# Two attentions on one core: the first takes its tiles in pairs, the second spreads its maxima another way

## The diff under test

In the first attention TensorE takes two tiles a step: the scores of both (at one step with two groups of maxima between them), then groups of maxima, then the products of two earlier tiles. The exponentials get a fourth buffer. TensorE's program for all batches is written out, without a loop; the other engines keep theirs. The first scores of a batch wait for one half of the shifted queries at a time.

In the second attention the transposes of `mx` stand behind the scores of tile 1 instead of tile 0, and the spread behind those of tile 2; `mx` has two buffers, and starts as the maximum of tiles 0 and 1 instead of a copy. The spread multiplies the identity by the reduced maxima on VectorE (`diag`) and then takes ones times `diag`, two matmuls in plain float32, in place of small ones with high and low parts. The low part of the next queries moves from VectorE to GpSimd, the high part on ScalarE to the start of a step; SyncE issues the next queries ahead of the context rows.

```diff
...
-        mx, mb = sb("mx", [P, HQ]), sb("mb", [P, HQ])
-        mcol, mh, ml = sb("mcol", [P, FT]), sb("mh", [P, FT], F32R), sb("ml", [P, FT], F32R)
-        identr = sb("identr", [P, P], F32R)
+        mx, mb = two("mx", [P, HQ]), sb("mb", [P, HQ])
+        mcol, diag = sb("mcol", [P, FT]), sb("diag", [P, HQ])
...
                 for i in range(2):
+                    load_next(2 * u + 3 + i, 1 - i)
                     refill(2 * u + 2 + i, i)
-                    load_next(2 * u + 3 + i, 1 - i)
+            load_next(B - 1, 1)
             refill(B - 2, 0)
-            load_next(B - 1, 1)
             refill(B - 1, 1)
             sp.wait_ge(stored, 16 * B)
...
-                        use = 2 * j + half + (2 if j >= 2 else 0)
+                        use = 2 * j + half + (2 if j >= 3 else 0)
                         r = (USES * i + use) % RING
                         if use < 4:
                             if from_(b, 1):
                                 pe.wait_ge(s_scaled, SC * b - 3 + use)
-                        elif use in (8, 9):
+                        elif use in (10, 11):
                             if from_(b, 1):
-                                pe.wait_ge(mb_ready, 2 * (b - 1) + use - 7)
+                                pe.wait_ge(mb_ready, 2 * (b - 1) + use - 9)
                         else:
-                            pe.wait_ge(s_scaled, SC * b + (use - 4 if use < 8 else use - 6) + 1)
+                            pe.wait_ge(s_scaled, SC * b + (use - 4 if use < 10 else use - 6) + 1)
...
-                        mm = pe.transpose(tb[:, (q - lo) * P:(q - lo + 1) * P], mx[:, q * P:(q + 1) * P], g.ident[:, :])
+                        mm = pe.transpose(tb[:, (q - lo) * P:(q - lo + 1) * P], mx[1 - i][:, q * P:(q + 1) * P], g.ident[:, :])
                     mm.then_inc(mT_ready, 1)
                 def spread():
-                    pe.wait_ge(m_split, b)
+                    pe.wait_ge(diag_ready, b)
                     for half in range(2):
                         if front:
-                            pe.wait_ge(s_scaled, SC * b + half + 1)
-                        r = (USES * i + 4 + half) % RING
-                        for q in range(3 * half, 4 + 3 * half):
-
-                            lo, hi = max(q * P, half * HALF), min((q + 1) * P, (half + 1) * HALF)
-                            for m in (mh, ml):
-                                mm = pe.matmul(ring[r][:, lo - half * HALF:hi - half * HALF],
-                                               m[:, q:q + 1].broadcast_to([P, P]), identr[:, lo - q * P:hi - q * P],
-                                               start=(m is mh), stop=(m is ml), skip_group_check=True)
-                        mm.then_inc(mb_psum, 1)
+                            pe.wait_ge(s_scaled, SC * b + half + 3)
+                        pe.matmul(ring[(USES * i + 6 + half) % RING][:, 0:HALF], g.ones[:, :],
+                                  diag[:, half * HALF:(half + 1) * HALF], start=True, stop=True).then_inc(mb_psum, 1)
...
                 for j in range(NK):
                     if front:
                         scores(j)
-                    if back and j == 0:
+                    if back and j == 1:
                         maxima(0)
                     if end and j < LAG:
                         for t in ((NK - LAG - 1 + j,) if j < LAG - 1 else (NK - 2, NK - 1)):
                             output(b - 2, t, i)
-                    if back and j == 0:
+                    if back and j == 1:
                         maxima(1)
-                    if back and j == 1:
+                    if back and j == 2:
                         spread()
...
-            dve.tensor_copy(identr[:, :], g.ident[:, :]).then_inc(one_set, 1)
-            dve.wait_ge(one_set, 3)
-
-            def low_q(b, i):
-                dve.wait_ge(q_high, b + 1)
-                dve.tensor_tensor(Ql[i][:, :], Q[:, :], Qh[i][:, :], ALU.subtract).then_inc(q_split, 1)
+            def reduced(b, k):
+                lo, hi = TI[k]
+                dve.wait_ge(mT_ready, 2 * (b - 1) + k + 1)
+                dve.tensor_reduce(mcol[:, lo:hi], tb[:, 0:(hi - lo) * P].rearrange("p (a n) -> p a n", n=P),
+                                  X, ALU.max).then_inc(mT_taken, 1)
             def step(b, pair, i, front, nxt, back, end):
...
-                            r = (USES * i + 2 * j + half + (2 if j >= 2 else 0)) % RING
+                            r = (USES * i + 2 * j + half + (2 if j >= 3 else 0)) % RING
                             dve.wait_ge(s_ready, SC * b + 2 * j + half + 1)
                             rk = g.rk[0:n, b, j, 8 * half:8 * half + 8]
                             dve.tensor_tensor(
                                 S[i][0:n, j, half * HALF:(half + 1) * HALF].rearrange("p (h q) -> p h q", h=8),
                                 ring[r][0:n, 0:HALF].rearrange("p (h q) -> p h q", h=8),
                                 rk.unsqueeze(2).broadcast_to([n, 8, NQ]), ALU.mult).then_inc(s_scaled, 1)
-                    if back and j == 0:
-
-                        for k, (lo, hi) in enumerate(TI):
-                            dve.wait_ge(mT_ready, 2 * (b - 1) + k + 1)
-                            dve.tensor_reduce(mcol[:, lo:hi],
-                                              tb[:, 0:(hi - lo) * P].rearrange("p (a n) -> p a n", n=P),
-                                              X, ALU.max).then_inc(mT_taken, 1)
+                    if back and j == 1:
+                        reduced(b, 0)
+                    if front and j == 1:
+                        dve.wait_ge(s_scaled, SC * b + 4)
+                        dve.tensor_tensor(mx[i][:, :], S[i][:, 0, :], S[i][:, 1, :], ALU.max).then_inc(mx_ready, 2)
+                    if back and j == 1:
+                        reduced(b, 1)
                         dve.wait_ge(mT_taken, 2 * b)
                         if from_(b, 2):
                             dve.wait_ge(mb_psum, 2 * (b - 1))
-                        dve.tensor_copy(mh[:, :], mcol[:, :]).then_inc(m_high, 1)
-                        dve.wait_ge(m_high, b)
-                        dve.tensor_tensor(ml[:, :], mcol[:, :], mh[:, :], ALU.subtract).then_inc(m_split, 1)
-                    if front:
-
+                        dve.tensor_tensor(diag[:, :].rearrange("p (a n) -> p a n", a=FT),
+                                          mcol[:, :].unsqueeze(2).broadcast_to([P, FT, P]),
+                                          g.ident[:, :].unsqueeze(1).broadcast_to([P, FT, P]), ALU.mult).then_inc(diag_ready, 1)
+                    if front and j >= 2:
                         dve.wait_ge(s_scaled, SC * b + 2 * j + 2)
-                        if j == 0:
-                            dve.tensor_copy(mx[:, :], S[i][:, 0, :]).then_inc(mx_ready, 1)
-                        else:
-                            dve.wait_ge(mx_ready, NK * b + j)
-                            dve.tensor_tensor(mx[0:n, :], mx[0:n, :], S[i][0:n, j, :], ALU.max).then_inc(mx_ready, 1)
-                    if nxt and j == NK - 3:
-                        low_q(b + 1, 1 - i)
-            low_q(0, 0)
+                        dve.wait_ge(mx_ready, NK * b + j)
+                        dve.tensor_tensor(mx[i][0:n, :], mx[i][0:n, :], S[i][0:n, j, :], ALU.max).then_inc(mx_ready, 1)
             s = steps(step)
...
+            def low_q(b, i):
+                pool.wait_ge(q_high, b + 1)
+                pool.tensor_tensor(Ql[i][:, :], Q[:, :], Qh[i][:, :], ALU.subtract).then_inc(q_split, 1)
+
             def step(b, pair, i, front, nxt, back, end):
+                if nxt:
+                    low_q(b + 1, 1 - i)
...
                 act.wait_ge(q_in, 16 * b + 16)
+                if from_(b, 2):
+                    act.wait_ge(s_ready, SC * (b - 1))
                 act.activation(Qh[i][:, :], Q[:, :], ACT.Copy).then_inc(q_high, 1)
             def step(b, pair, i, front, nxt, back, end):
+                if nxt:
+                    high_q(b + 1, 1 - i)
                 if back:
                     if from_(b, 2):
                         act.wait_ge(shifted, NK * (b - 1))
                     for half in range(2):
-                        r = (USES * i + 4 + half) % RING
+                        r = (USES * i + 6 + half) % RING
                         act.wait_ge(mb_psum, 2 * (b - 1) + half + 1)
...
-                    if nxt and j == AT - 2:
-                        high_q(b + 1, 1 - i)
             high_q(0, 0)
...
     CHUNKS = [(0, CHUNK), (CHUNK, 2 * CHUNK), (2 * CHUNK, SEQ0)]
-    PRE = {1: (0,), 2: (1, 2), 3: (3,), 4: (4, 5), 5: (6,), 6: (7, 8), 7: (9,), 8: (10, 11)}
+    BETWEEN = {6: (6, 7)}
+    BEHIND = {0: (0, 1), 2: (2, 3), 4: (4, 5), 8: (10, 11)}
+    LAST = {6: (8, 9)}
...
-        pr = sb("pr", [P, 3, 2, HALF])
+        pr = sb("pr", [P, 4, 2, HALF])
...
             def prob(h, j):
-                return pr[:, j % 3, h // 8, (h % 8) * NQ:(h % 8 + 1) * NQ]
```

(55 more changed lines are left out.)

## What the kernel has to compute

```python
# first attention (head width 16): the last 16 context rows go another way
s = einsum('bhqd,bhkd->bhqk', ln(q), ln(k)) * 16 ** -0.5      # 1484 keys
ctx = einsum('bhqk,bhkd->bhqd', softmax(s, -1), v)
# second attention (head width 128)
s = einsum('bqhd,bkhd->bhqk', rmsnorm(q, gq), rmsnorm(k, gk)) / sqrt(128)   # 1500 keys
out = einsum('bhqk,bkhd->bqhd', softmax(s, -1), v)
```

## The kernel as it stood

| | before |
|---|---|
| time, median of three | 2623.57 us |
| profiled execution: its own time, its span | 2625.33 us, 2623.6 us |
| granted TensorE clock, mean of the span | 0.903 |
| busy in the span: PE, DVE, ACT, POOL | 2223.8, 1781.6, 1187.0, 1236.7 us |
| first to last score product of the first attention | 913.6 to 1390.8 us |
| first to last product with the context in the second attention | 1773.8 to 2450.3 us |
| subtractions on POOL in the second attention (L1150) | 192, mean 2762 ns |
| exponentials in the first attention (L1398) | 384, mean 544 ns |
| running maximum on DVE in the second attention (L1130) | 176, mean 1630 ns |
| scaling on DVE in the second attention (L1106) | 384, mean 612 ns |

### One profiled run, no edit

How to read it: one execution, slowest core, us unless ns; L and a number is a source line. 1 busy time by engine, 2 the same in 40 slices (tenths; PEclk the granted TensorE clock), 3 DMA queues, 4 the chain that set the end, 5 groups by cost and what they waited for, 6 DMA issues and landing times. The chain is left out here.

```text
span 2623.6 us, 47067 instructions
## 1 busy us (share of the span) xinstructions
PE 2223.8 (85%) x16760; PEld 1749.7 (67%) x16760; DVE 1781.6 (68%) x2275; ACT 1187.0 (45%) x2007; POOL 1236.7 (47%) x988
## 2 busy tenths in 40 slices
PE   6999999999954599999996776958898989898675
PEld 4887888787832476666674343448888888888543
DVE  5878888888855465555552336968888888887057
ACT  5888888888820154445451123513232323233202
POOL 5666666666510243333330211318686868687300
PEclk9999999999976599999998687979898989899887
DMA  3232323232213133222220622241121212120500
GB/s 99 111 143 109 142 109 142 109 139 113 120 54 86 69 117 113 103 105 103 103 77 31 205 80 75 86 121 50 50 98 49 98 49 98 49 99 20 208 5 14
DMA packets 93876, 246.16 MB, mean 94 GB/s; under 512 B 19409, under 2 KB 65394, under 8 KB 84450
## 3 DMA queue, kind: packets, MB, share of 16 engines
q1 hardware_dynamic: 87602, 231.17, 24.6%
q10 hardware_dynamic: 4608, 9.44, 0.9%
q0 software_dynamic: 1536, 3.67, 0.5%
HBM read 144.25 MB, written 100.01 MB: 93 GB/s over the span
## 5 line engine op out<-in xcount | busy, mean ns | idle before, releaser
L1150 POOL TENSOR_TENSOR a_S<-a_S,a_mb 128x896 f32<-128x896 f32 x192 | 523.2, 2762 | 218.3 <-ACT a_mb L1173 218.3
L317 DVE TENSOR_REDUCE rk<-n_sq 128x1024 f32 (+2 forms) x384 | 465.6, 1213 | 129.3 <-ACT n_sq L255 126.9
L255 ACT ACTIVATE n_sq<-n_slot 128x1024 f32<-128x1024 f32 (+1 forms) x384 | 394.3, 1027 | 140.3 <-PE n_slot L211 131.8
L994 PEld LDWEIGHTS a_ob<-a_y,a_S 128*128 128x128 f32 (+1 forms) x2688 | 346.8, 203 | 6.9 <-issue 1.9
L994 PE MATMUL a_ob<-a_y,a_S 128*128 128x129 f32 (+1 forms) x2688 | 349.8, 286 | 1.7 <-issue 1.7
L209 PE MATMUL n_slot<-n_wh,n_yh 128*128 128x512 f32 (+1 forms) x768 | 318.3, 414 | 25.1 <-POOL n_yl L153 25.1
L1453 DVE TENSOR_REDUCE a_mpart<-a_pre 112x2 f32<-112x1024 f32 (+1 forms) x192 | 219.1, 1178 | 176.1 <-PE a_pre L1312 176.0
L1398 ACT ACTIVATE a_pr<-a_sc 128x448 f32<-128x448 f32 (+1 forms) x384 | 208.3, 544 | 249.7 <-PE a_sc L1340 238.8
L1179 ACT ACTIVATE a_S<-a_S 128x896 f32<-128x896 f32 x192 | 181.1, 950 | 271.1 <-POOL a_S L1150 270.7
L211 PE MATMUL n_slot<-n_wh,n_yl 128*128 128x512 f32 (+1 forms) x768 | 303.7, 395 | 0.0
L210 PE MATMUL n_slot<-n_wl,n_yh 128*128 128x512 f32 (+1 forms) x768 | 302.0, 393 | 0.0
(11 more groups left out here) (336 smaller groups left out, 4043.6 us busy)
## 6 DMA issues: line engine op xcount, KB each, us to landing
vdram<-n_v SPq DMA_DIRECT2D x16, 1632.0 KB, 5.3
a_v<-vdram SPq DMA_DIRECT2D x16, 1632.0 KB, 6.9
kTdram<-n_kT SPq DMA_DIRECT2D x16, 1484.0 KB, 5.0
a_kT<-kTdram SPq DMA_DIRECT2D x16, 1484.0 KB, 6.5
n_yT<-in_ctxT SPq DMA_DIRECT2D x16, 750.0 KB, 8.9
yhdram<-n_yh SPq DMA_DIRECT2D x16, 750.0 KB, 6.4
yldram<-n_yl SPq DMA_DIRECT2D x16, 750.0 KB, 8.5
a_yh<-yhdram SPq DMA_DIRECT2D x16, 750.0 KB, 6.6
```

The lines of the kernel that those rows point to most:

```text
L255: act.activation(sq[0:n, w, :], slot[w][0:n, :], ACT.Square).then_inc(slot_free, 1)
L317: dve.tensor_reduce(g.rk[0:n, b, j, 8 * s:8 * s + 8], sq[0:n, (2 * j + s) % 3, :].rearrange("p (h d) -> p h d", h=8), X, ALU.add)\
L994: mm = pe.matmul(ob[k][:, (q - lo) * (C + 1):(q - lo + 1) * (C + 1)], S[k_][0:n, j, q * P:(q + 1) * P], y1[k_][0:n, j, :], start=(j == 0 a ...
L1150: pool.tensor_tensor(S[1 - i][0:n, j, :], S[1 - i][0:n, j, :], mb[0:n, :], ALU.subtract)\
```

## Forecast, written ahead of the run

The prediction took both attentions to be set by TensorE. From 2624 us it took 35 for the first attention and 45 for the second, giving 2544 us, range 2490 to 2592.

## On the chip

Faster: a run takes 5.4% less time than it did.

The changed kernel takes 2483.14 us, the median of four runs (2480.82 to 2485.76), against 2623.57 us: a ratio of 0.9463, 95% interval 0.9447 to 0.948. The profiled execution took 2484.97 us, its span is 2483.2 us, and the granted clock over the span rose from 0.903 to 0.921.

What follows compares the result with a forecast made beforehand.

Steps and rivals of the forecast that it cites:

- the second attention: Second attention: with the transposes one tile later TensorE's 3.78 us wait goes, 3 us for 15 batches, 45 us.
- the time of a batch: Second attention: 41 us a batch, taken from estimates of bare work: TensorE 40 us, VectorE 37, GpSimd near 39.
- TensorE's sum: Second attention, a batch: 40 us, from 72 score products of 0.2 us, 168 context records of about 0.12, 5 more.
- 5 us more: Second attention: the remainder in TensorE's 40 us a batch, beside score products and context records.
- GpSimd's twelve subtractions: Second attention: 33 to 34 us of subtractions, with exponential, high and low part in a row near 39 a batch.
- VectorE's 37 us: Second attention, a batch: 24 scalings of 0.61 us, 11 maxima of 1.63 us and 4 us more.
- The first attention: First attention: unrolling TensorE's program and halving its changes of shape were to save 35 us for the stage.
- Writing out TensorE's program: First attention: unrolling gives some 30 us, from 27.7 us a batch at the tail's rate against 477 over 16 batches.
- ScalarE's loop: First attention: the loop of ACT (ScalarE), still there, was to take an unsized part of the unrolling's 30 us.
- Two tiles a step: First attention: about 2.7 us of switches spared a batch, less waits for exponentials: net 1 us a batch.
- a new wait for the exponentials: First attention: the second tile's scores wait some 0.3 us for the first's 0.54 us exponentials, six times a batch.
- The way to the slower side: GpSimd's longer chain stretches a second-attention batch to 46 us, ACT's loop eats the first stage's gain: about 2645 us; slower 0.07.

## Looking back

### Why the prediction was right in its direction and too small

The forecast was 2544 us with a range of 2490 to 2592; the kernel took 2483. The mechanisms named were the right ones. The term that was mis-sized is the second attention: 45 us forecast, 95 measured.

**The main cause.** Before the change TensorE and VectorE waited for each other once in every batch of the second attention. TensorE stood 3.8 us until VectorE had the last running maximum, ran the next products at the lower clock (granted 0.91 to 0.94 in stretches of 80 us), and VectorE then stood 3.0 us until the second group of transposes came. In 480 us of that stage, before (us in total, times, longest us):

```profile
PE a_tb L1009 <- DVE a_mx L1130: 41.9, 11, 3.8
...
DVE a_mcol L1114 <- PE a_tb L1009: 33.8, 17, 3.0
```

and the products with the context of one tile right behind that wait and of the next tile (start, us):

```profile
1930.85 3.22 PE L994 MATMUL a_ob<-a_y,a_S 128*128 128x129 f32 x14
...
1935.91 1.72 PE L994 MATMUL a_ob<-a_y,a_S 128*128 128x129 f32 x14
```

The granted clock is 0.50 (1.2 GHz) from 1930 to 1934 us and 1.00 (2.4 GHz) from 1936 us on; TensorE had stood idle from 1926.17 to 1929.95 us.

After the change the waits between the same tiles are the following, and the clock is 1.00:

```profile
PEld a_tb L1007 <- DVE a_mcol L1068: 5.0, 12, 0.5
PE a_tb L1007 <- DVE a_mcol L1068: 2.7, 12, 0.3
```

A batch went from 44.3 to 37.8 us. With the transposes put back behind the first tile and the low part of the queries put back on VectorE the kernel took 2572.6 us, 89 us more than the changed one, and a batch took 44.3 us again: these two edits explain the stage. The transposes put back behind the first tile alone cost 40 us, the low part alone 22; together they cost 27 us more than their sum, because VectorE is late by the low part just where TensorE waits for it (3.84 us instead of 2.31), and the granted clock is lower behind the longer wait (0.91 to 0.94 instead of 0.96 to 0.98).

**The step that failed: the time of a batch.** The second attention was put at 45 us by this step. The prediction added up each engine's bare work (TensorE 40, VectorE 37, GpSimd 39 us) and took 41 us a batch, a little above the largest. The chip gave 37.8, below two of the three.
- TensorE's sum was too large. It took 0.12 us for each of the 168 records with the context, from a row in which 14 take 1.72 us. That row holds the end of the last record, under which the next products already issue: 28 records take 3.29 us, so 14 more add 1.57, which is 0.112 us each and 1.3 us less a batch. The "5 us more" for transposes and spread were too much as well: after the change TensorE is busy 78.19 of 80 us, 36.9 a batch. Whole tiles read from start to start, before the change too, take 2.78 us for six score products and 14 records: twelve are 33.4 us, and some 3.5 are left for the rest.
- GpSimd's twelve subtractions take 12 x 2.75 = 33 us, the low part 2.58, and its pauses for the exponential, the high part and the spread come to (22.8 + 12.4) us in 480 us, 2.8 a batch: 38.3 by these means, 37.8 by the count, not 39.
- VectorE's 37 us were right as a sum of its rows (76.47 of 80 us busy, which is 36.1 a batch), but they are not bare work: its rows beside GpSimd hold waiting, as the part on the slower side shows. Before the change it was busy 67.72 of 80 us, 37.5 a batch. So of the 6.5 us gained a batch, 1.4 are less work and 5.1 are idle time that went.

**The first attention: 35 us forecast, 44 measured.** Writing out TensorE's program was put at 30 us, less something for ScalarE's loop, which stayed. With only TensorE's loop put back the kernel took 2510.5 us: 27 us, and no cost of ScalarE's loop is seen (its waits there are all for TensorE's scores). Two tiles a step were put at 16 us net; with one tile a step put back the kernel took 2503.2 us: 20 us. The reasoning held in both halves: fewer idle stretches at changes of shape (read as TensorE's, though the rows are its weight load's), and a new wait for the exponentials of the first tile of a pair (forecast 0.3 us, measured 0.39 on average). What made the sum too small was mostly the allowance for ScalarE.

**The way to the slower side** was GpSimd and VectorE slowing each other until a batch takes 46 us. They do slow each other, but no more than before the change: from 1780 to 2260 us a subtraction on GpSimd takes 2.75 us on average, 2.81 before. The traces show how. In the changed kernel the first maximum starts on VectorE at 1900.97 us, while GpSimd's last subtraction of a batch runs until 1902.34; it ends at 1903.29, 0.95 us behind it. All 164 of the stage's 176 maxima that start while GpSimd is at work end 0.95 us (0.945 to 0.956) behind GpSimd's instruction, whether they take 1.4 or 2.9 us in all; with GpSimd paused, in the run with the low part back on VectorE, the first maximum takes 1.07 us. The other way round, GpSimd's low part that starts at 1904.24 us during the making of the diagonal ends 1.94 us behind that, after 2.58 us; with the old spread, which makes no diagonal, it takes 2.10 us. VectorE's scalings, which read the scores from PSUM, take 0.61 to 0.62 us in either case. So of two such instructions the one that starts later waits for the end of the other. The Trainium skill, "SBUF — State Buffer", section "Who interferes with whom", says that a VectorE instruction with two inputs in SBUF contends with a GpSimd instruction that reads SBUF, and calls the ports that they share an exclusive lock. The traces agree, with the 0.95 us above.

This is also why the low part, put back on VectorE, costs 1.4 us a batch and not its own 2.99. Most of the 2.99 us is waiting for a subtraction (with GpSimd idle it takes 1.08 us), and the first maximum no longer waits (1.07 us instead of 2.32). VectorE is then busy 74.77 of 80 us, 36.6 a batch, only 0.5 more than with the change; the other 0.9 us are idle.

**The spread by a diagonal and ones**, on which the prediction put no price, has none that can be measured: with the old spread the kernel took 2478.2 us (2475.7 to 2482.9), against 2483.1 (2480.8 to 2485.8). Its trace has 310 scalings in 480 us, 37.2 us a batch against 37.8, which hints at a small cost of the new spread; the times overlap, so that is not shown.

### What to carry to other kernels

Where two engines wait for each other once in every round, count both waits and the lower clock behind them: moving one of the two requests a tile later can give back most of all three. Here, with the low part on VectorE, it took a batch from 44.3 to 39.2 us, and moving the low part as well took it to 37.8. Price an engine's bare work from start to start of whole tiles, not from the duration of a row that holds the last instruction's end. And when work moves between VectorE and GpSimd, look at what the other engine does in that moment: where both read two operands from SBUF they take turns, and a row's duration holds the waiting. Of the 2.99 us moved off VectorE 1.08 were work, and a batch became 1.4 us shorter.

### What the runs showed of the hardware

- TensorE's loop in the first attention cost 3.4 to 4.0 us at each of five turns, in either order of the work, and nothing when written out. Its loop in the second attention, also of two batches, shows no such stretch: the longest idle time put down to issue there is 0.8 us after the change. The first loop has about 1960 matmul and weight-load records a turn (4 x 490), the second about 1030 (4 x 258). A record need not be an instruction (a plain float32 product shows as two). The Trainium skill, "Runtime: NRT & Kernel Launch", section "Instruction fetch mechanics", gives TensorE's instruction buffer as 2048 instructions, refilled in blocks of 256, and says that a taken branch to a target outside the current window of two pages waits for a fetch. With waits and branches counted the first loop may pass 2048 and the second not, while by their records both are longer than two blocks. So the traces may fit the first size and hardly the second; no run here changed a loop's size alone, and the cause of the stretch stays open.
- At a change of shape TensorE's weight load idles 0.24 to 0.31 us in the rows before the change (means of 0.26 us before the products with the values and 0.31 before the maxima with one tile a step, written out), with nothing to wait for in the profile. The products lose less: in one such place the first product of the maxima starts 0.30 us behind the last score product (1102.57 to 1102.87 us), where score products follow each other after 0.20. The Trainium skill, "TensorEngine Tiling (Array Packing)", section "Key Properties", says that a change of the tiling mode drains TensorE; the stretches between 128x128, 32-row and 17-column products would fit that, but no row shows the mode or the drain itself.
- The multiplication that makes the diagonal takes 1.09 us in the changed kernel and 2.06 us on average with the transposes put back, where it falls on GpSimd's low part: the same instruction, and the turns of VectorE and GpSimd again. In one batch of that run the low part ends at 1912.40 us and the diagonal, begun at 1911.40, at 1913.35, again 0.95 us behind it.
